# The residual's loads of the last stage move from SyncE's queue to ScalarE's

## The edit

The four first loads and the load per channel leave SyncE's program and become ScalarE's. ScalarE scales channel n, then waits until VectorE is done with channel n - 1, and issues the load of channel n + 3 into the buffer that came free. Its loop over pairs of chunks is written out for the first and the last pair. Parts and stores stay as they were on SyncE's queue.

```diff
                 for piece in range(8):
                     load(0, 0, piece)
-                if not sums:
-                    for k in range(OR):
-                        sp.dma_start(res[k][:, :, :], res_v[k]).then_inc(res_loaded[k], 16)
-
                 def body(i, more):
...
                         sp.dma_start(out_v[i * BODY + n], src).then_inc(stored[n % OR], 16)
-                        if not sums and (more or n + OR < BODY):
-                            sp.dma_start(res[n % OR][:, :, :], res_v[i * BODY + n + OR]).then_inc(res_loaded[n % OR], 16)
...
                 @block.scalar
                 def _(act):
-                    with act.Fori(0, BODIES) as i:
-
+                    def load(c, k):
+                        act.dma_start(res[k][:, :, :], res_v[c]).then_inc(res_loaded[k], 16)
+
+                    def body(i, first, more):
                         act.wait_ge(scaled, i * BODY + 1)
                         act.activation(st[:, :, :], p.res_st[:, :, bass.ds(i * BODY, BODY)], ACT.Copy).then_inc(st_ready, 1)
                         act.wait_ge(st_ready, i + 1)
...
                             act.activation(flat(res[n % OR]), flat(res[n % OR]), ACT.Identity, scale=st[:, 0, n:n + 1],
                                            bias=st[:, 1, n:n + 1]).then_inc(scaled, 1)
+
+                            if (n or not first) and (more or n + OR - 1 < BODY):
+                                act.wait_ge(evacuated, i * BODY + n + 2)
+                                load(i * BODY + n + OR - 1, (n - 1) % OR)
+                    for k in range(OR):
+                        load(k, k)
+                    body(0, True, True)
+                    with act.Fori(1, BODIES - 1) as i:
+                        body(i, False, True)
+                    body(BODIES - 1, False, False)
```

## The computation

```python
x = x + _L0_conv_ref(_gn(x), ...)              # layer 0
# layer 1
left  = einsum('bikd,ed->bike', _gn(x), Wa) + ba
right = einsum('bkjd,ed->bkje', _gn(x), Wb) + bb
upd   = einsum('bikd,bkjd->bijd', left, right)  # last stage of the kernel
return _gn(x) + upd                             # and the normalised residual
```

## Where the time went without the edit

| what | value |
|---|---|
| time, median of 3 runs | 4363.62 us (4360.63 to 4364.59) |
| the profiled execution's own time | 4370.04 us |
| its span | 4368.3 us |
| granted TensorE clock, mean of the span | 0.952 of full speed |
| last stage | from about 3600 us to the end |
| PE (TensorE) busy, share of the span | 86% |
| ACT (ScalarE) busy, share of the span | 57% |
| HBM read and written, whole kernel | 834.48 MB, 531.44 MB |
| transfers of the last stage | pieces of parts 1152 KB each, residual and output 576 KB each |

### Its profile

How to read it: one execution, slowest core, us unless ns; L and a number is a source line. 1 busy time by engine, 2 the same in 40 slices (tenths; PEclk the granted TensorE clock), 3 DMA queues, 4 the chain that set the end, 5 groups by cost and what they waited for, 6 DMA issues and landing times. The chain is left out here.

```text
span 4368.3 us, 81930 instructions
## 1 busy us (share of the span) xinstructions
PE 3770.7 (86%) x27941; PEld 3031.9 (69%) x27941; DVE 2903.4 (66%) x5131; ACT 2491.6 (57%) x3849; POOL 2384.4 (55%) x1223
## 2 busy tenths in 40 slices
PE   6995999999996999995888888589999986788787
PEld 3555888888885888884444444378888885666676
DVE  7885777777775666666888888777877852222222
ACT  5874777777775555553666666455666542222222
POOL 1114666666663555553888888798998930000000
PEclk9997999999998999997999999889999998899899
DMA  7765898898987999995888888599999989999998
GB/s 245 270 242 179 289 312 299 290 316 289 311 300 227 358 379 385 379 378 209 313 325 323 321 324 322 180 256 300 305 301 304 297 236 401 405 406 407 406 402 332
DMA packets 1108017, 1367.75 MB, mean 313 GB/s; under 512 B 26234, under 2 KB 965684, under 8 KB 1101748
## 3 DMA queue, kind: packets, MB, share of 16 engines
q1 hardware_dynamic: 1107892, 1366.02, 90.4%
HBM read 834.48 MB, written 531.44 MB: 313 GB/s over the span
## 5 line engine op out<-in xcount | busy, mean ns | idle before, releaser
L814 PE MATMUL mix_bank<-mix_pb,mix_pa 128*128 128x384 f16 x2304 | 771.8, 335 | 230.3 <-DMA mix_pa<-a_parts 230.3
L815 PE MATMUL mix_bank<-mix_pb,mix_pa 128*128 128x384 f16 x2304 | 770.3, 334 | 0.0
L816 PE MATMUL mix_bank<-mix_pb,mix_pa 128*128 128x384 f16 x2304 | 769.2, 334 | 0.0
L643 PE MATMUL zset<-const_rows,pj_rt 128*128 128x256 f16 x2304 | 628.7, 273 | 45.0 <-POOL pj_yl L622 45.0
L645 PE MATMUL zset<-wh,pj_yh 128*128 128x256 f16 x2304 | 628.6, 273 | 0.0
L646 PE MATMUL zset<-wl,pj_yh 128*128 128x256 f16 x2304 | 628.6, 273 | 0.0
L647 PE MATMUL zset<-wh,pj_yl 128*128 128x256 f16 x2304 | 628.6, 273 | 0.0
L910 DVE SCALAR_TENSOR_TENSOR mix_o<-mix_bank,mix_res 128x384 f32<-128x384 f32 x384 | 206.7, 556 | 563.6 <-PE mix_bank L816 397.4
L697 DVE SCALAR_TENSOR_TENSOR zset<-zset,pj_sig 128x512 f32<-128x512 f32 x576 | 401.8, 699 | 267.5 <-ACT pj_sig L669 267.5
L814 PEld LDWEIGHTS mix_bank<-mix_pb,mix_pa 128*128 128x128 f16 x2304 | 332.7, 144 | 296.5 <-issue 240.8
L622 POOL TENSOR_TENSOR pj_yl<-x_rows,pj_yh 128x512 f16<-128x512 f32 x288 | 333.0, 1156 | 316.2 <-ACT pj_yh L657 316.2
(11 more groups left out here) (230 smaller groups left out, 10097.4 us busy)
## 6 DMA issues: line engine op xcount, KB each, us to landing
mix_pb<-b_parts SPq DMA_DIRECT2D x128, 1152.0 KB, 10.4
mix_pa<-a_parts SPq DMA_DIRECT2D x128, 1152.0 KB, 12.9
x_rows<-in_x SPq DMA_DIRECT2D x24, 3072.0 KB, 15.0
r_rows<-r_full SPq DMA_DIRECT2D x24, 3072.0 KB, 19.0
a_parts<-pj_stage_a SPq DMA_DIRECT2D x72, 1024.0 KB, 5.2
b_parts<-pj_stage_b SPq DMA_DIRECT2D x72, 1024.0 KB, 9.0
ab_sum<-mix_o SPq DMA_DIRECT2D x128, 576.0 KB, 8.3
join_x<-in_x SPq DMA_DIRECT2D x96, 768.0 KB
```

The source lines that it names most:

```text
L643: pe.matmul(dst, lhsT=rt[k][:, t0 // QT, kt * 128:(kt + 1) * 128], rhs=p.const_rows[:, u, w], start=True, stop=False)
L814: pe.matmul(dst, lhsT=a_hi, rhs=b_hi, start=(kt == 0), stop=False)
L815: pe.matmul(dst, lhsT=a_hi, rhs=b_lo, start=False, stop=False)
L816: last = pe.matmul(dst, lhsT=a_lo, rhs=b_hi, start=False, stop=(kt == KT - 1))
```

## On the chip

Run time went up by 0.62%.

The changed kernel takes 4389.51 us (median of 4 runs, 4385.63 to 4394.91), the kernel before 4362.73 us beside it: ratio 1.0062, 95% interval 1.0045 to 1.0080. It is slower by 27 us, beyond the range of the prediction. The profiled execution of the changed kernel took 4385.63 us (span 4383.8 us), that of before 4370.04 us.

The account below looks back on a forecast made before the run. The prediction took the full DMA engines (406 GB/s) to bound the last stage; up to 4.4 us at its end and a swallowed late start summed to 0 to +4 us, so about 4365 us, range 4343 to 4382.

Parts of the forecast that it names:

- The transfers set the pace of the stage, and no engine does: Last stage: from about 3600 us the DMA engines are full; 302 MB take 744 us at 406 GB/s.
- that wait was no gain on offer: Last stage: VectorE's 166 us wait for the scaled residual mostly vanishes, but behind a full pool brings no gain.
- The rate is the limit of the 16 engines and stays: Last stage: 406 GB/s hardly depends on what transfers are mixed, so it is taken as the engines' limit.
- more than keeps the 46 us a chunk: Last stage: TensorE's wait for parts, 170.5 us before, grows about enough to keep 46 us per chunk.
- the residual would overtake the parts: Last stage: with its own queue the residual overtakes queued parts and stores.
- the time at which the last part of all lands (3 loads, 4.4 us): Stage end: three residual loads of 576 KB now share the pool with the last part, 4.4 us at 406 GB/s.
- The late start of the first chunk is swallowed by the full pool: Start of last stage: the first chunk starts a few microseconds later, which the full pool swallows.
- The slower alternative, a rate 2% lower through finer interleaving of two queues: Last stage: rate 2% lower through finer interleaving, giving 4380 us; slower by over 0.2% had chance 0.24.
- What ScalarE issues costs it little: Last stage: the loads ScalarE now issues cost it little, as it is busy a fifth of the stage.

## Afterwards

### Why the prediction was wrong

The main cause of the measured outcome: on its own queue the residual goes past the parts (TensorE's operands, loaded in 16 chunks of 8 channels), so TensorE starts each chunk with less queued behind the chunk's last part, and in the last stage each of the 15 chunks after the first takes 47.7 us instead of 46.6 us. With the three overtaking loads of each chunk held until the parts had landed, still on ScalarE's queue, the chunk took 46.7 us and the loss fell from 0.62% to 0.17%; with the first four loads back behind the first parts as well, it was gone (ratio 1.0006, 0.9996 to 1.0015).

How the time goes is shown in part. Behind a chunk's last part stood 5.9 MB before the change and 4.1 MB after it, and new transfers are issued only when VectorE is done with the chunk's first channel, 7.6 us after TensorE's start. Just then, 8 to 12 us after the start, the pool (the 16 DMA engines together) moves 357 GB/s instead of 402, which costs 0.4 us a chunk. The other 0.7 us go in a second dip 16 to 21 us after the start, 344 GB/s instead of 398, with 4.0 MB issued and not yet moved; it comes and goes with the first one, but why is open.

- *The transfers set the pace of the stage, and no engine does.* Right on the average, and the loss lies where it fails: after each chunk's start new transfers wait for TensorE and VectorE. VectorE's 166 us of waiting for the scaled residual went to 6 us (67.6 us of waiting for stores came instead) and the kernel became slower; when the three loads were held, 117 us of it came back and the kernel became faster. So that wait was no gain on offer, as predicted.
- *The rate is the limit of the 16 engines and stays.* This is the step that failed. 406 GB/s is the rate of a full pool, and it was full only because enough was queued behind each chunk's last part. The mean fell to 395 GB/s, not evenly, but in two dips after each chunk's start, so TensorE's wait for parts grew by more than keeps the 46 us a chunk. The prediction had seen that the residual would overtake the parts, and asked only what that does to the time at which the last part of all lands (3 loads, 4.4 us). It costs in each chunk: 1.08 us, 15 times, 16.2 us. The step left out is a subtraction per chunk: bytes queued behind the last part, over the rate, less the 7.5 us to the next issue. It gives the sign (7.2 us before the change, 2.8 us after it) and not the size: 7 us after the start only 4.6 and 1.9 us of work were really left, and the second dip isn't in it.
- *The late start of the first chunk is swallowed by the full pool.* Wrong in the profiles. The four first residual loads shared the pool with the first parts; the first chunk started 32.7 us after the stage's first issue instead of 26.1 us, and the pool then stood at 18 GB/s for 3 us. Putting these loads back behind the first parts, with three loads of each chunk held, shortened the stage by 5.9 us (4360.93 to 4356.11 us by the times). With the three loads not held it gained only 2.6 us, and in both cases the intervals of the ratios overlap, so the size of this term rests on the traces.
- *The slower alternative, a rate 2% lower through finer interleaving of two queues.* The size was near (2.7%), the mechanism was not this one. With the three loads of each chunk held, two queues moved 403 to 404 GB/s in mid-stage; and on a single queue, with the last piece of each chunk issued two channels later (3.5 MB behind the last part), both dips came, down to 292 GB/s, and the kernel was slower by 0.93%. A remainder of 2 to 3 GB/s between one queue and two is within what these runs leave open.
- *What ScalarE issues costs it little.* Right: an issue took 0.37 to 0.51 us of a channel's 4.4 us or more, and the longest, among the first four, 0.93 us. ScalarE was busy 23% of mid-stage, nearer a quarter than the fifth that was read.

The Trainium skill, "DMA: Bandwidth & Descriptors", section "Issuing engines are not separate DMA queues", says that transfers issued from several engines run on the same 16 DMA engines and that issuing from more than one only saves issue time. By it the change would be neutral, and the traces agree as far as the rate of a full pool goes (403 to 404 GB/s against 406). Its section "Queues, rings and completion order" says that an engine goes round-robin between the queues that have work; the traces agree: in 10 us the parts' queue moved 890 packets and the residual's 889 (below), and a residual load landed in 8.5 us while a piece of the parts issued late in a chunk took 18.2 us.

Left open: what slows the pool in the second dip. It stood beside the first one in each run that had it, on one queue too (346 GB/s with the last piece issued later), and went with it when the three loads were held (397 GB/s), but bytes were not short there: 4.0 MB with the change, 4.2 MB with the loads held.

### What to carry to other kernels

A full transfer queue is a result of order: before moving a stream to a queue of its own, ask what it overtakes, and at each place where new issues wait for compute, compare the bytes that will still be queued with the time to the next issue. Here 5.9 MB against a gap of 7.5 us was enough and 4.1 MB was not, although at 400 GB/s even that is 10.3 us: part of it moves before the last part lands, so leave a margin. Waits of an engine behind a full pool need not be a gain on offer: VectorE's wait for the residual went from 166 to 6 us and the time rose.

### What the hardware showed unexpectedly

The two queues shared the DMA engines by packets here, not by bytes. At the start of the changed kernel's last stage, with parts on SyncE's queue (q1) and the residual on ScalarE's (q10), the queues from 3600 to 3610 us (packets, MB, share of 16 engines):

```profile
q1 hardware_dynamic: 890, 2.63, 68.0%
q10 hardware_dynamic: 889, 1.30, 36.3%
```

890 packets against 889, so the stream with the larger rows got twice the bytes.

A busy share near 1 didn't say that the pool ran at its full rate: in the dip of 292 GB/s (the last piece issued later, on one queue) it still reads 0.99, and in the change's of 340 GB/s 0.99, against 1.05 at 406 GB/s. A byte takes more of the engines' time there; only the column of GB/s shows the loss.
